# The FFN's k product in three f32r products, with VectorE's work on a chunk in another order

## What was changed

The k product uses w_k and x_k split in a rounded f32r part and the f32r remainder: high x high, high x low and low x high, summed in PSUM. ScalarE rounds x_k, VectorE subtracts for the remainder; for w_k ScalarE and GpSimd do so once. TensorE waits for the remainder before the k product and for the mix of x_r only before the gate product. VectorE's `mix` makes x_k ahead of x_r, and `add_ffn` of chunk c-1 stands behind the mix of chunk c+1, where it was the last step of its own chunk.

```diff
@@ TensorE, ffn
-                    pe.wait_ge(mixed, ff(b, w, c) + 1 + 1)
+                    pe.wait_ge(xk_low_made, ff(b, w, c) + 1)
                     pe.wait_ge(k_relu, ff(b, w, c) + 1)
...
+                    steps = [(kt, ws, xs) for kt in range(KT)
+                             for ws, xs in ((w_k_high, xk_high), (w_k_high, xk_low), (w_k_low, xk_high))]
                     for mt in range(KT):
-                        for kt in range(KT):
-                            last = mm(pb[:, mt, :], w_k[:, kt, mt * P:(mt + 1) * P], x_k[c % 2][:, kt, :],
-                                      start=kt == 0, stop=kt == KT - 1)
+                        for k, (kt, ws, xs) in enumerate(steps):
+                            last = mm(pb[:, mt, :], ws[:, kt, mt * P:(mt + 1) * P], xs[c % 2][:, kt, :],
+                                      start=k == 0, stop=k == len(steps) - 1)
                     last.then_inc(k_made, 1)
 
+                    pe.wait_ge(mixed, ff(b, w, c) + 1 + 1)
                     pe.wait_ge(gate_ready, ff(b, w, c) + 1)
@@ ScalarE, ffn: behind the square of chunk c
+                    if c + 1 < NCH:
+                        round_xk(b, w, c + 1)
                     act.wait_ge(gate_made, ff(b, w, c) + 1)
...
+            def round_xk(b, w, c):
+                act.wait_ge(k_mixed, ff(b, w, c) + 1)
+                A(xk_high[c % 2][:], x_k[c % 2], ACT.Copy).then_inc(xk_high_made, 1)
@@ ScalarE, before the first FFN
             copy_xnt(0, 0, 0)
+            act.wait_ge(w_loaded, 16 * 5)
+            A(w_k_high[:], w_k[:], ACT.Copy).then_inc(wk_high_made, 1)
...
             act.wait_ge(kc_copied, 2)
+            round_xk(0, 0, 0)
             copy_xnt(0, 0, 1)
@@ GpSimd
+            pool.wait_ge(wk_high_made, 1)
+            g.tensor_tensor(w_k_low[:], w_k[:], w_k_high[:].bitcast(fp32), ALU.subtract).then_inc(wk_low_made, 1)
@@ VectorE, mix
-                for dst, mu in ((x_r, mur), (x_k, muk)):
+                for dst, mu, made in ((x_k, muk, k_mixed), (x_r, mur, mixed)):
...
-                last.then_inc(mixed, 1)
+                    last.then_inc(made, 1)
+
+            def lower_xk(b, w, c):
+                dve.wait_ge(xk_high_made, ff(b, w, c) + 1)
+                v.tensor_tensor(xk_low[c % 2][:], x_k[c % 2], xk_high[c % 2][:].bitcast(fp32),
+                                ALU.subtract).then_inc(xk_low_made, 1)
@@ VectorE, ffn
                     if c + 1 < NCH:
                         mix(b, w, c + 1)
+                    if c > 0:
+                        add_ffn(b, w, c - 1)
                     if c + 3 < NCH:
-                        normalise(b, 2 * w, c + 3)
+                        ln_stats(b, 2 * w, c + 3)
+                        lower_xk(b, w, c + 1)
+                        ln_apply(b, 2 * w, c + 3)
                     elif w == 0:
-                        normalise(b, 1, c + 3 - NCH)
-                    elif c >= 2:
-                        with dve.If(b < BATCH - 1):
-                            normalise(b + 1, 0, c - 2, ahead=True)
-                            if c == NCH - 1:
-                                mix(b + 1, 0, 0, ahead=True)
+                        ln_stats(b, 1, c + 3 - NCH)
+                        if c + 1 < NCH:
+                            lower_xk(b, w, c + 1)
+                        ln_apply(b, 1, c + 3 - NCH)
+                    else:
+                        if c + 1 < NCH:
+                            lower_xk(b, w, c + 1)
+                        if c >= 2:
+                            with dve.If(b < BATCH - 1):
+                                normalise(b + 1, 0, c - 2, ahead=True)
+                                if c == NCH - 1:
+                                    mix(b + 1, 0, 0, ahead=True)
+                                    lower_xk(b + 1, 0, 0)
                     if w == 0 and c >= 2:
                         lower(b, c - 2)
-                    add_ffn(b, w, c)
+                add_ffn(b, w, NCH - 1)
```

More of the change, by code:

```diff
@@ L88, in sem @@
             return ctx.enter_context(nc.semaphore(name))
-        w_r, w_k, w_v = sb("w_r", [P, KT, C]), sb("w_k", [P, KT, C]), sb("w_v", [P, KT, C])
+        w_r, w_v = sb("w_r", [P, KT, C]), sb("w_v", [P, KT, C])
+        wk_bytes = region("wk_bytes", 4 * KT * C)
+        w_k, w_k_low = place("w_k", [P, KT, C], fp32, wk_bytes), place("w_k_low", [P, KT, C], f32r, wk_bytes)
+        w_k_high = sb("w_k_high", [P, KT, C], f32r)
         mur, muk = sb("mur", [P, KT]), sb("muk", [P, KT])
@@ L173, in macaron_block @@
         prod = place("prod", [P, BPC, C], fp32, ks_at[1] + TILE)[:]
+        xk_parts = [[place(f"xk_{part}{i}", [P, KT, CH], f32r, slots_bytes + (3 + j) * SLOT + i * TILE) for i in range(2)]
+                    for j, part in enumerate(("high", "low"))]
+        xk_high, xk_low = xk_parts
         kact = [probs[i] for i in range(2)]
@@ L218, in macaron_block @@
         mixed = sem("mixed")
+        k_mixed = sem("k_mixed")
+        xk_high_made, xk_low_made, wk_high_made, wk_low_made = (
+            sem("xk_high_made"), sem("xk_low_made"), sem("wk_high_made"), sem("wk_low_made"))
         gate_made, gate_ready = sem("gate_made"), sem("gate_ready")
@@ L629, in _ @@
             pe.wait_ge(kc_copied, 3)
+            pe.wait_ge(wk_low_made, 1)
             with pe.Fori(0, BATCH) as b:
@@ L782, in ffn @@
                         with act.If(b < BATCH - 1):
+                            round_xk(b + 1, 0, 0)
                             copy_xnt(b + 1, 0, 1)
+            def round_xk(b, w, c):
+                act.wait_ge(k_mixed, ff(b, w, c) + 1)
+                A(xk_high[c % 2][:], x_k[c % 2], ACT.Copy).then_inc(xk_high_made, 1)
             def y_copy(n, p, c):
@@ L885, in _ @@
                 high_parts(b, Y_SPLITS[EARLY:])
-                for c in range(2):
-                    copy_xnt(b, 2, c)
+                copy_xnt(b, 2, 0)
+                round_xk(b, 1, 0)
+                copy_xnt(b, 2, 1)
                 ffn(b, 1)
@@ L1088, in _ @@
             v.tensor_tensor(w_kc_low[:], pc[:, :, 0:C], w_kc[:].bitcast(fp32), ALU.subtract).then_inc(kc_copied, 1)
+            lower_xk(0, 0, 0)
             lead = count[0]
@@ L1250, in _ @@
                         mix(b, 1, 0)
+                        lower_xk(b, 1, 0)
                 ffn(b, 1)
```

## The computation

```python
def ffn(x, W_r, W_k, W_v, mu_r, mu_k):
    x_prev = jnp.concatenate([jnp.zeros((B, 1, C), x.dtype), x[:, :-1, :]], axis=1)
    xr = mu_r * x + (1.0 - mu_r) * x_prev
    xk = mu_k * x + (1.0 - mu_k) * x_prev
    r = jax.nn.sigmoid(jnp.einsum('btc,dc->btd', xr, W_r))
    k = jnp.einsum('btc,dc->btd', xk, W_k)
    k_act = jnp.square(jax.nn.relu(k))
    return r * jnp.einsum('btc,dc->btd', k_act, W_v)

# x: (2, 2048, 256), fp32
x = x + 0.5 * ffn(layernorm(x), ...)
x = x + attention(layernorm(x), ...)      # 16 heads, latent 64
x = x + 0.5 * ffn(layernorm(x), ...)
```

## The kernel as it stood

| what | value |
|---|---|
| time, median of 3 runs | 1202.21 us (1200.91 to 1205.28) |
| the profiled execution: time, span | 1199.62 us, 1197.8 us |
| TensorE (PE) busy | 1159.5 us, 97% |
| VectorE (DVE) busy | 991.2 us, 83% |
| ScalarE (ACT) busy | 745.1 us, 62% |
| GpSimd (POOL) busy | 299.7 us, 25% |
| k product, L487, busy | 60.0 us in 128 records |
| subtraction of 128x1024 into f32r on DVE, L1068 | 1221 ns each |
| first `xn` of the first FFN, 29.49 us | DVE idle 8.42 us before it, ended by POOL's rstd, L920 |

### Its profile

How to read it: one execution, slowest core, us unless ns; L and a number is a source line. 1 busy time by engine, 2 the same in 40 slices (tenths; PEclk the granted TensorE clock), 3 DMA queues, 4 the chain that set the end, 5 groups by cost and what they waited for, 6 DMA issues and landing times.

```text
span 1197.8 us, 21938 instructions
## 1 busy us (share of the span) xinstructions
PE 1159.5 (97%) x6356; PEld 622.0 (52%) x6356; DVE 991.2 (83%) x1265; ACT 745.1 (62%) x924; POOL 299.7 (25%) x363
## 2 busy tenths in 40 slices
PE   6999899999999999999999999999999999999997
PEld 5777633333333333389767775333333333336885
DVE  4885578999999999977878765989999999998774
ACT  3344277887787787852343433787887787787232
POOL 3033322133233233201011422223233233231110
PEclk9999989999999999999999998999999999999999
DMA  6034754264264261121220358165264254220211
GB/s 250 37 129 188 142 111 53 74 111 66 72 104 73 72 113 48 36 73 36 72 72 1 141 171 148 42 92 87 73 101 74 74 101 76 73 72 11 62 53 53
DMA packets 43588, 102.96 MB, mean 86 GB/s; under 512 B 10304, under 2 KB 18624, under 8 KB 36800
## 3 DMA queue, kind: packets, MB, share of 16 engines
q1 hardware_dynamic: 43520, 102.14, 37.0%
HBM read 59.92 MB, written 25.43 MB: 71 GB/s over the span
## 4 chain that ended last, share of the span: by engine, by line
PE 82%; DVE 7%; issue 4%; DMA 2%; POOL 2%; ACT 1%; DVEq 0%; SPq 0%; POOLq 0%; ACTq 0%
PE pc L596 39%; PE pd L522 7%; PE pa L583 7%; PE pb L583 4%; PE pd L510 3%; PE pd L583 3%; PE pc L496 3%; PE pb L487 3%; PE pc L712 2%; PE pb L541 2%; PE pc L541 2%; PE pa L470 1%; PE pa L604 1%; PE pb L712 1%; DVE acc L1205 1%
## 5 line engine op out<-in xcount | busy, mean ns | idle before, releaser
L1205 DVE TENSOR_TENSOR acc<-acc,probs 128x1024 f32<-128x1024 f32 (+3 forms) x528 | 560.2, 1061 | 40.4 <-POOL probs L960 25.3
L596 PE MATMUL pc<-probs,vb 128*64 128x512 f32 (+3 forms) x2560 | 523.1, 541 | 1.7 <-POOL probs L960 1.6
L960 POOL TENSOR_SCALAR_AFFINE_SELECT probs<-probs 128x256 f32<-128x256 f32 x256 | 213.8, 842 | 525.9 <-ACT probs L872 523.7
L596 PEld LDWEIGHTS pc<-probs,vb 128*64 128x64 f32 x2560 | 160.9, 137 | 269.4 <-issue 220.5
L872 ACT ACTIVATE probs<-pa 128x1024 f32<-128x1024 f32 (+3 forms) x208 | 186.0, 894 | 143.4 <-PE pa L583 133.1
L872 ACT ACTIVATE probs<-pb 128x1024 f32<-128x1024 f32 (+2 forms) x224 | 208.4, 930 | 11.3 <-DVE acc L1205 8.7
L872 ACT ACTIVATE probs<-pd 128x1024 f32<-128x1024 f32 (+3 forms) x208 | 181.5, 872 | 8.5 <-DVE acc L1198 3.8
L583 PEld LDWEIGHTS pa<-qs,ks 49*128 49x128 f32 x416 | 39.0, 184 | 145.1 <-ACT probs L872 105.9
L583 PE MATMUL pa<-qs,ks 49*128 49x512 f32 (+3 forms) x416 | 96.8, 462 | 4.0 <-DVE slots L1075 2.3
L583 PE MATMUL pb<-qs,ks 49*128 49x512 f32 (+2 forms) x448 | 87.3, 383 | 2.4 <-issue 2.1
L583 PE MATMUL pd<-qs,ks 49*128 49x512 f32 (+3 forms) x416 | 77.0, 364 | 1.8 <-ACT probs L872 1.8
(11 more groups left out here) (139 smaller groups left out, 1510.5 us busy)
## 6 DMA issues: line engine op xcount, KB each, us to landing
vb<-slots SPq DMA_DIRECT2D x16, 1024.0 KB, 9.3
rden<-rden_scratch SPq DMA_DIRECT2D x32, 512.0 KB, 6.5
qs<-qk_scratch SPq DMA_DIRECT2D x96, 128.0 KB
ks<-qk_scratch SPq DMA_DIRECT2D x96, 128.0 KB
qk_scratch<-q_parts SPq DMA_DIRECT2D x8, 1024.0 KB, 4.2
qk_scratch<-k_parts SPq DMA_DIRECT2D x8, 1024.0 KB, 4.2
x_sb<-in_x SPq DMA_DIRECT2D x8, 512.0 KB, 3.5
out<-x_sb SPq DMA_DIRECT2D x8, 512.0 KB, 3.0
```

What stands on the lines that cost most here:

```text
L596: last = mm(pc[h * LAT:(h + 1) * LAT, c % 2, off:], vb[par][:, j, h * LAT:(h + 1) * LAT], probs[u % NP_BUF][:, h, off:], start=u in FIRST, ...
L960: g.affine_select(out=tile, in_=tile, compare_op=ALU.is_ge, fill=0.0, base=0, pattern=[[0, 2], [1, P]], channel_multiplier=-1).then_inc(ma ...
L1205: v.tensor_tensor(a, a, probs[u % NP_BUF][:, :, off:], ALU.add).then_inc(summed, 1)
```

## A guess before measuring

The prediction took TensorE (11.22 us a chunk) and VectorE (11.32) to bound the FFN together. Terms of +2.6, +0.4 and about -0.5 us made +2.5, less about 1 for overstatement: 1203.5 us, range 1196.5 to 1209.5.

## On the chip

New time over old: 1.007, so slower.

The changed kernel takes 1209.84 us (median of 4 runs, 1208.29 to 1214.77) against 1201.56 us before in the same session (4 runs, 1200.88 to 1205.28): a ratio of 1.007, 95% interval 1.005 to 1.009. It is 8.3 us slower. A second set of 10 runs of the same kernel gave 1208.38 us against 1200.68, ratio 1.0058 (1.0038 to 1.0078).

What follows compares the result with a forecast made beforehand.

Steps and rivals of the forecast that it cites:

- TensorE's gain: On TensorE, twelve f32r products of 2.77 us replace the 3.44 us k product: 0.67 us off a chunk, then 10.55 us.
- VectorE becomes the bound in the first FFNs: In the first FFN VectorE sets the pace after the change; at most 0.2 of TensorE's 0.67 us a chunk is kept.
- the subtraction fills most of VectorE's 1.58 us pause for GpSimd's rstd: Between statistics and scaling, VectorE's added 1.22 us subtraction takes up most of its 1.58 us wait for GpSimd.
- so VectorE stays at about 11.0 us a chunk: VectorE's chunk in the first FFN, 11.32 us before, was put at about 11.0 us with the subtraction added.
- the sum: All FFN terms together: +2.5 us, less about 1 for possible overstatement.
- the first FFN of batch 0: Opens about 4 us later, as statistics and subtraction precede chunk 1's k product; about 1.4 comes back: +2.6 us.
- GpSimd's weight remainders: At the first FFN's start, ScalarE's added roundings push these back: 1 us of the 4 us later opening.
- Its counterpart in batch 1: The second batch's first FFN: +1.4 us at its start, +0.4 at its end.
- The second FFN of batch 0: One of the second FFNs, whose light VectorE after chunk 1 wins back the start's loss: about -0.5 us together.
- The last FFN: The second batch's second FFN, the other one in the about -0.5 us forecast for both second FFNs together.
- the new order as neutral: The additions' later place got no cost term; the faster case, about 1193 us, had them off VectorE's late path.
- the 10.7 that the k products alone were forecast to give: 0.67 us a chunk over 16 chunks, 10.7 us, if TensorE alone set the pace.

## Afterwards

### Why the prediction was wrong

The forecast was no change: 1203.5 us, within 1196.5 to 1209.5, with 0.14 on slower by over 0.5%. Measured were 1209.84 us and a ratio of 1.007 (1.005 to 1.009), just outside the range.

**The main cause of the measured outcome** is VectorE's subtraction of x_k's remainder, 1.2 us a chunk on an engine that had no room for it: in the first FFNs VectorE repeated a chunk in 11.32 us, TensorE in 11.22. Without it (the second product reading the rounded part again) the kernel took 1199.67 us against 1201.42 before, ratio 0.9993, where the change as made has 1.007: some 8 to 9 us by the ratios (the changed kernel had 1.007 and, run again, 1.0058), and 9.4 to 9.9 us in the FFN stages of the profiles (225.7 and 226.2 against 216.3), for that one instruction and TensorE's wait for it. With VectorE's additions put back at their old place the same instruction cost about 10 us (1207.99 us, ratio 1.0051, with it and 1197.56 us, ratio 0.9965, without it).

**Right: TensorE's gain.** Forecast was a k product of 2.77 us in place of 3.44, and a TensorE chunk of 10.55 us in place of 11.22. The product took 2.78 us in the second FFN's first chunk and 2.84 to 2.96 in most others. With the subtraction left out and the additions at their old place, so that VectorE did not hold TensorE back, k products of the first FFN started 10.54 and 10.53 us apart.

**Right: VectorE becomes the bound in the first FFNs.** TensorE waited 10.2 us in all for the remainder, in 9 places, where before it had gone through most chunks without a pause.

**The step that failed: that the subtraction fills most of VectorE's 1.58 us pause for GpSimd's rstd, "so VectorE stays at about 11.0 us a chunk".** VectorE repeated in 12.2 to 12.3 us. The 11.0 did not follow from the rows either: had the pause taken in the whole subtraction, the repeat would have stayed at 11.32 us, above TensorE's 11.22, and nothing of TensorE's gain would have been kept there. The pause ends when GpSimd has turned the variance into rstd in two steps, 0.23 and 1.04 us long. In the 8 of 24 cases where the subtraction stands behind the statistics, GpSimd's first step took 1.00 us and ended 0.09 us behind the subtraction; only then did the second begin, and VectorE idled another 1.25 us. So the pause shrank by 0.33 us, not by 1.2, and came behind the subtraction. With the subtraction put ahead of the statistics, the step was 0.23 us in all 24 cases, the pause 1.58 us again, and VectorE repeated in 12.54 and 12.46 us: the place in the pause was worth 0.2 to 0.3 us, not 1.2. The Trainium skill has the rule, in "SBUF — State Buffer", section "Who interferes with whom": a VectorE instruction with two inputs in SBUF contends with a GpSimd instruction that reads SBUF. In its section "Summary: rules for kernel authors" the same page says that the one that issues second is fully blocked until the first is over. The trace agrees: the subtraction reads two SBUF tiles, and the 0.23 us step that meets it becomes 1.00 us and ends 0.09 us behind it. What the runs show is that the step is long only where the two coincide; that it is the shared port, and not some other coupling of the two engines, rests on that page.

**What it did to the sum.** The forecast had the first FFN of batch 0 at +2.6 us: 4 lost at its start, 1.4 won back. The trace has +1.6 at the first k product and +3.35 at the second, then +4.5 and +5.5, and +4.8 at its end. Of the 4 forecast for its start, 1 was for GpSimd's weight remainders; the first scaling behind them came 0.7 us later. Its counterpart in batch 1 was put at +0.4 and came to 2.6 longer (51.4 us between its first k product and the projections, against 48.8). The second FFN of batch 0 was to be even or a little shorter and came to 2.9 longer (49.7 against 46.8): the k product of its chunk 1 waited 1.83 us for the remainder, and the transposes at the batch boundary 2.31 us for VectorE's normalisation (1.16 before). The last FFN was +0.9. That is 11.2 us in the FFN stages (11.7 in a second profile), where +2.5 was forecast. About 1.5 us of it comes back in batch 0's first projection chunk (13.34 us instead of 14.84), whose value product before the change waited 1.26 us for the FFN's last additions and now does not.

**Missed altogether: the new place of the additions costs too.** The forecast treated the new order as neutral. With the new order alone and the fp32 product the kernel took 1206.51 us against 1201.42, ratio 1.0037 (1.0024 to 1.0051). The v product of chunk c writes the PSUM tile that the additions of chunk c-1 read, and these now stand behind a whole mix. In chunk 1 of the first FFN the v product waited 2.14 us, then took 5.38 us instead of 3.62 at a mean granted clock of 0.72. The costs of the subtraction and of the new place don't simply add. While VectorE holds TensorE back at the k product, TensorE arrives late at the v product as well, and the second wait is short (3.4 us in all, against 8.5 without the subtraction). The FFN stages together with the first projection chunk of each batch, where such a wait can also fall, take 242.6 us before. With the subtraction, the additions' old place gives 251.4 us and the new one 252.4 and 252.9; without it, 240.6 and 243.0. So the new place costs 1.0 to 1.5 us beside the subtraction and 2.4 without it; by the ratios about 1 to 2 us and 3 us, with intervals that overlap, so the difference between these two is not shown. With both taken away, the kernel took 1197.56 us against 1200.68, ratio 0.9965: 3.1 us of the 10.7 that the k products alone were forecast to give.

**Open.** The FFN stages with the projections' first chunks are 9.8 to 10.3 us longer than in the profile of before, the medians only 7.7 to 8.3 us. The rest of the attention stages, which the change doesn't touch, differs by up to 7.0 us between profiles (953.6 to 960.6), and there is one profile of the kernel before; whether attention is on average shorter after the change wasn't settled. How much each lower-clock stretch adds to a median wasn't isolated either.

### What to carry to other kernels

Before moving work from TensorE to VectorE, compare their repeats in the very stage: here they were 11.22 and 11.32 us, so 0.67 us off one and 1.2 us onto the other could win nothing even with the whole 1.2 inside VectorE's pause. A pause in which VectorE waits for GpSimd is not free room for an instruction with two SBUF inputs, since GpSimd's step may sit it out, as it did here; look at that step's longest duration, as its median did not show it (0.23 us, with 1.00 at most). And when an addition that empties a PSUM tile is pushed behind other work, look for the product that writes this tile next: here its wait showed fully (8.5 us against 3.4) only once the first bottleneck was gone, so test such a reordering by itself. A split of a profile by stages can flatter a kernel too, when a wait slips over the border of a stage: look at the first waits behind it.

### What the runs showed of the hardware

- A GpSimd step on 128x4 elements took 0.23 us alone and 1.00 us beside a VectorE subtraction of 128x1024 with both inputs in SBUF, ending 0.09 us behind it.
- It may go the other way as well. In the changed kernel's start GpSimd's weight remainder took 2.03 us, where one of the same size took 1.29 us later on, and VectorE's two mixes beside its end took 2.30 us instead of 1.41. The timelines of VectorE and GpSimd:

```profile
14.50 1.22 DVE L1048 TENSOR_TENSOR diff<-xnt 128x1024 f32<-128x1024 f32 x1
15.76 2.30 DVE L1051 SCALAR_TENSOR_TENSOR rden<-diff,muk,xnt 128x512 f32<-128x512 f32 x2
```

```profile
14.83 2.03 POOL L949 TENSOR_TENSOR w_k_low<-w_k,w_k_high 128x512 fp32r<-128x512 f32 x1 [2.12 <-ACT w_k_high L823]
22.90 1.29 POOL L952 TENSOR_TENSOR w_q_low<-slots,w_q 128x512 fp32r<-128x512 f32 x1 [6.04 <-ACT w_val L832]
```

  First GpSimd seems to wait for VectorE's difference, then VectorE for GpSimd; the 0.9 us that the mixes lost are part of the 1.6 us by which the first k product came later. This pair was only read from the trace.
- A wait of 2.14 us of TensorE was followed by a stretch at a mean granted clock of 0.72, in which 16 products took 5.38 us instead of 3.62. There a short wait cost nearly double what the list of waits shows (2.14 us listed, 3.9 us lost). Not every such wait does it: in the kernel before, TensorE waited 2.07 us ahead of the transposes at 30.93 us, and the v product behind them took its usual 3.62 us.
